# The output's products of a linear recurrence, placed one beat later in a table of beats

## The chip, the cores and the metric

The kernel runs on one core of a Trainium2 chip. The metric is the device time of one execution in microseconds (us). The time before is the median of three runs, 1679.01 us (1677.73 to 1679.11).

## The reference

All of it is float32, with 2048 tokens of width 512. The layer adds four blocks to a residual stream x, each on a layer norm of x:

```python
x = x + attention(layernorm(x))      # gated delta rule, 6 heads
x = x + ffn(layernorm(x))            # mixture of 32 experts, 4 per token, and a shared expert
x = x + recurrence(layernorm(x))     # 64 complex states
x = x + ffn(layernorm(x))            # the same weights again
```

The two blocks that the change touches are the recurrence and the shared expert and gate of the second mixture:

```python
Bu = x @ (gamma * B).T                       # complex, 64 states
h[t] = A * h[t-1] + Bu[t]                    # complex, over all tokens in order
y = Re(h) @ C_re.T - Im(h) @ C_im.T + D * x

shared = (silu(x @ shared_gate) * (x @ shared_up)) @ shared_down
scores = sigmoid(x @ gate_w.T)               # then groups, the top 4, weights, places
```

## The kernel before

The program is written by hand, one instruction queue per engine (TensorE, VectorE, ScalarE, GpSimd, SyncE), with semaphores between them; no scheduler reorders anything. The residual stream X stays on chip as 16 tiles of 128 tokens. The attention comes first, then the first mixture (`m = 0`), then the recurrence together with the second mixture (`m = 1`), then the second mixture's experts.

The part of concern is `mixture_beats` with `m = 1`. It has six **rounds** `s` = 0 to 5 of twelve **beats** `b`. Every engine walks the same table, and each does in a beat what its own functions `back`, `front`, `var`, `norm`, `shared` and `gate` say, in that order. What a round `s` of 1 to 4 holds:

- `back(n, b)`, n = s - 1: the recurrence on block n of 512 tokens (four tiles). In beats 0 and 1 TensorE makes the two input products u0 and u1 (four matmuls of 128x512 each, L1431). VectorE turns them by a table of angles (L1726), adds them (L1730), scans over the tokens (L1735) and makes one of the two products for the way back (L1738), GpSimd the other (L1774). In beats 3 to 6 TensorE makes the output products y0 to y3, one tile each, twelve matmuls of 128x128 (L1441 to L1443: D times the input, and the two halves of the output matrix), in two PSUM banks by turns. VectorE adds tile j into X one beat later and takes its moments (L1744 to L1748).
- `front(i)` in beats 0, 3, 6 and 9: one tile of the recurrence's next block is normalized. VectorE takes the moments of the tile after it and makes this tile's 1/std and -mean/std (L1699 to L1717); ScalarE writes the normalized tile (L1516); TensorE transposes it into PSUM bank 0 (four transposes, L1417); ScalarE copies bank 0 out (L1519). Round 4 has none, since there is no fifth block.
- `var` in beat 7 and `norm` in beats 8 to 11: the four tiles that the recurrence has just finished are normalized for the mixture. VectorE adds epsilon to the four variances (L1552), GpSimd raises them to the power -1/2 (L1768), VectorE writes the tile (L1560), SyncE stores it for the experts' gathers, TensorE transposes it into bank 0 (L1355), and ScalarE copies it out (L1488).
- `shared(r, b)`, r = s + 2: the shared expert on four tiles. In beats 0 to 7 TensorE makes one product each of gate or up (four matmuls of 128x512, L1376), ScalarE a tanh of every second one (L1495), VectorE two products with it (L1567, L1570). In beats 8 to 11 come the products with `shared_down` (L1384), and VectorE adds them into X (L1577).
- `gate`, in rounds 2 to 4 of this span: the gate of the four tiles of the round before. Its products are in beat 0 (L1397), and VectorE's chain for it follows: sigmoid, group maxima, top 4, masks, counts (L1598 to L1658) in beats 0 to 2, more in beats 5 to 8. GpSimd (L1782, L1783) and TensorE (L1403, L1404, L1410) have parts of it.

Within one beat the order on every engine is that of the loop: `back`, `front`, `var`, `norm`, `shared`, `gate`. Bank 0 is one buffer: `front` and `norm` share it, and each waits until ScalarE has copied out the one before:

```python
w.wait_ge(*A_FX.at("xl", i))     # front: the normalized tile is written
w.wait_ge(*bank0[0])             # front and norm: bank 0 has been copied out
```

y0 waits for both products of the way back, so for VectorE (`V_BK` "p") and GpSimd (`G_BK` "p").

Of the kernel before, what the change touches and what calls it, by code (L numbers as in the profile page):

```python
# [106 lines left out]
def program(nc, a, out):  # L107
    ctx = ExitStack()
    with ctx:
# [1121 lines left out]
        def gate_beat(m, n, step):  # L1231

            t = GATE_STEPS[step]
            if m == 0:
                if n == 3 and step in ("lg", "sc"):
                    return 3 + t
                return (0, 5.25, 10, 14.75)[n] + t + (0.5 if n == 0 and t >= 3 else 0)
            return 12 * (n + 2) + (t if n == 3 else 1.5 * t)

        def mixture_beats(m, var, norm, shared, gate, front, back, mine="", last=2):  # L1240

            events = sorted((gate_beat(m, n, step), n, step) for n in range(4) for step in mine.split() if step != "map" or n == 3)
            if m == 0:
                var(m, 3)
            for s in range(2) if m == 0 else range(6):
                r = s + 2 * m
                for b in range(12):
                    if m == 0 and s == 0 and b == last:
                        norm(m, NT - 1)
                    if m == 1 and 1 <= s < 5:  # L1250
                        back(s - 1, b)
                        if s < 4 and b % 3 == 0:
                            front(4 * s + b // 3)
                        if b == 7:
                            var(m, s - 1)
                        if b >= 8:
                            norm(m, 4 * (s - 1) + b - 8)
                    if s > 0 and b == 0:
                        shared(r - 1, 12)
                    shared(r, b)  # L1260
                    if m == 1 and s == 0 and b >= 8:
                        front(b - 8)
                    while events and events[0][0] < 12 * s + b + 1:
                        t, n, step = events.pop(0)
                        gate(4 * m + n, step)
            shared(r, 12)
# [22 lines left out]
        def sp_mixture(e, w, m):  # L1289
# [38 lines left out]
            else:  # L1328
# [12 lines left out]
                for n in range(4):  # L1341
                    e.dma_start(X[:, 4 * n:4 * n + 4, :], yd[512 * n:512 * n + 512, :].rearrange("(i p) n -> p i n", p=128)).then_inc(d_xi[n], 16)
            mixture_beats(m, idle, norm, shared, gate, idle, idle, "ld")
            expert_beats(m, idle, idle, down)

        def pe_mixture(e, w, m):
# [74 lines left out]
            def back(n, b):  # L1421
                u = n % 2
                if b < 2:
                    w.wait_ge(d_bw, 32)
                    w.wait_ge(*A_FT.at("xt", 4 * n + 3))
                    if n == 0:
                        w.wait_ge(*(A_BT.at("bt", E - 1), V_EX.at("h", E - 1))[b])
                    else:
                        w.wait_ge(*V_BK.at(f"x{2 + b}", n - 1))
                    for k in range(4):  # L1430
                        ins = e.matmul(PS[:, 1 + 2 * b, :], BW[:, b, k, :], xr[:, u, k, :], start=k == 0, stop=k == 3)  # L1431
                    ins.then_inc(*P_BK.did(f"u{b}", n))
                if 3 <= b < 7:
                    j = b - 3
                    bank, lt = 1 + 2 * (j % 2), slice(j * 128, j * 128 + 128)
                    w.wait_ge(*V_LI.at("d", 0))
                    w.wait_ge(*V_BK.at(f"x{j - 2}" if j > 1 else "p", n))
                    w.wait_ge(*G_BK.at("p", n))
                    for k in range(4):
                        y = PS[:, bank, k * 128:k * 128 + 128]  # L1440
                        e.matmul(y, xr[:, u, k, lt], dD[:, k, :], start=True, stop=False)  # L1441
                        e.matmul(y, pr[:, 0, lt], CWt[:, 0, k * 128:k * 128 + 128], start=False, stop=False)  # L1442
                        ins = e.matmul(y, pr[:, 1, lt], CWt[:, 1, k * 128:k * 128 + 128], start=False, stop=True)  # L1443
                    ins.then_inc(*P_BK.did(f"y{j}", n))
# [24 lines left out]
            def down(m, x):  # L1469
# [7 lines left out]
                ins.then_inc(*P_DN.did("d", y))  # L1477

            mixture_beats(m, idle, norm, shared, gate, front, back, "lg pos m0 m1 m2 m3")
            expert_beats(m, turn, hidden, down)  # L1480

        def act_mixture(e, w, m):
# [56 lines left out]
            if m == 0:  # L1539
                attention_done(w)  # L1540
            mixture_beats(m, idle, norm, shared, gate, front, idle, "sc")
            expert_beats(m, turn, hidden, down)

        def dve_mixture(e, w, m):
            def col(j):
                return LS[:, j:j + 1]
# [7 lines left out]
            def norm(m, i):  # L1554
                if i < NT:
                    q = NT * m + i
                    w.wait_ge(*G_NV.at("rstd", 3 + i // 4 if m else 2))
                    w.wait_ge(*P_NX.at("xt", q - NXN))
                    w.wait_ge(*d_xn[q % NXN].at("out", q // NXN - 1))
                    e.tensor_scalar(XN[:, q % NXN, :], X[:, i, :], bmv[:, i, 0:1], rstd[:, i:i + 1], ALU.subtract, ALU.mult).then_inc(*V_NX.did("xn", q))  # L1560
# [158 lines left out]
            def back(n, b):  # L1719
                u, ns = n % 2, slice(n * 512, n * 512 + 512)  # L1720
                if b in (1, 2):
                    j = b - 1
                    w.wait_ge(*P_BK.at(f"u{j}", n))
                    w.wait_ge(d_rot, 32)
                    w.wait_ge(*V_BK.at("r", n - 1))
                    e.scalar_tensor_tensor(bu[:, j, :], PS[:, 1 + 2 * j, :], col(3 + j), (Ct, St)[j][:, ns], ALU.mult, ALU.mult).then_inc(*V_BK.did(f"u{j}", n))  # L1726
                if b == 2:
                    w.wait_ge(*V_BK.at("u1", n))
                    w.wait_ge(*V_BK.at("g", n - 1))
                    e.tensor_tensor(rr[:, :], bu[:, 0, :], bu[:, 1, :], ALU.add).then_inc(*V_BK.did("r", n))  # L1730
                    w.wait_ge(*V_BK.at("r", n))
                    w.wait_ge(*V_BK.at("p", n - 2))
                    w.wait_ge(*G_BK.at("p", n - 2))
                    init = 0.0 if n == 0 else gst[:, 1 - u, 511:512]
                    e.tensor_tensor_scan(gst[:, u, :], col(2).to_broadcast([128, 512]), rr[:, :], init, ALU.mult, ALU.add).then_inc(*V_BK.did("g", n))  # L1735
                    w.wait_ge(*V_BK.at("g", n))
                    w.wait_ge(*P_BK.at("y3", n - 1))
                    e.tensor_tensor(pr[:, 0, :], gst[:, u, :], Ct[:, ns], ALU.mult).then_inc(*V_BK.did("p", n))  # L1738
                if 4 <= b < 8:
                    j = b - 4  # L1740
                    i = 4 * n + j
                    w.wait_ge(*P_BK.at(f"y{j}", n))
                    w.wait_ge(*A_FX.at("xl", i))
                    e.tensor_tensor(X[:, i, :], X[:, i, :], PS[:, 1 + 2 * (j % 2), :], ALU.add).then_inc(*V_BK.did(f"x{j}", n))  # L1744
                    w.wait_ge(*V_BK.at(f"x{j}", n))
                    e.bn_stats(bst[:, i, :], X[:, i, :]).then_inc(*V_BK.did(f"s{j}", n))
                    w.wait_ge(*V_BK.at(f"s{j}", n))
                    e.bn_aggr(bmv[:, i, :], bst[:, i, :]).then_inc(*V_BK.did(f"a{j}", n))  # L1748
# [10 lines left out]
            if m == 0:  # L1759
                attention_done(w)  # L1760
            mixture_beats(m, var, norm, shared, gate, front, back, "p1 p2 p3 p4 p6 p7 o0 o1 o2 o3 add map", 0)
            expert_beats(m, idle, hidden, idle)

# [135 lines left out]
```

## Time and profile before

| | us |
|---|---|
| median of three runs | 1679.01 |
| the profiled execution, its own time | 1669.1 |
| its span, first to last instruction | 1667.3 |
| TensorE busy | 1539.4 |
| VectorE busy | 857.7 |
| GpSimd busy | 620.4 |
| ScalarE busy | 486.9 |
| rounds 1 to 4, about 1119.5 to 1406.3 | 286.8 |

The rounds can be told in the trace by their first input product (L1431): 1119.5, 1184.6, 1260.6 and 1335.7 us. PE is TensorE's matmul, DVE is VectorE, ACT is ScalarE, POOL is GpSimd. A float32 matmul of the program has two records in the trace, so the four matmuls of a shared product are eight records there. A row of the timeline merges neighbours of one kind; its second number is the time from the first one's start to the last one's end, and ends of matmuls are modelled, so the pitch of the work is read from start to start. What stands in brackets is how long the engine stood idle ahead of the row, and what ended the wait.

### The profile page before, as it was taken

To read this page: it belongs to the slowest core of one execution; us is meant where nothing else is said; L and a number is where in the kernel's file an instruction comes from. 1 tells how busy PE (TensorE), PEld (TensorE's weight loads), DVE (VectorE), ACT (ScalarE), POOL (GpSimd) and SP (SyncE) were. 2 spreads that over 40 slices of the span, in tenths; PEclk is the share of its full clock that TensorE was granted. 3 is DMA by queue.
4 is the path that set the end of the run, shared out by engine and by line. 5 is a ranking of instruction groups with operands and counts; after the bars stand their busy time and mean duration, and the time that the engine had idled before them with its cause. 6 is when DMAs were issued, how large, how long until landed. Compare 5 with 4: busy or idle time off the path is not lost.

```text
span 1667.3 us, 23705 instructions
## 1 busy us (share of the span) xinstructions
PE 1539.4 (92%) x8656; PEld 1105.2 (66%) x8656; DVE 857.7 (51%) x2372; ACT 486.9 (29%) x940; POOL 620.4 (37%) x1394
## 2 busy tenths in 40 slices
PE   5879999999999997989999999989999999999995
PEld 4657777777777775765558877545465655588774
DVE  4567888888887875545861111133454454411110
ACT  3544444444453442211002222122232200022221
POOL 1055666666665666520133434300010101334343
PEclk9879999999999998889999999999999999999998
DMA  7010010110110113114317998420000103479972
GB/s 260 8 28 23 20 40 20 26 33 20 26 33 20 26 26 97 45 56 176 115 32 220 301 285 276 131 101 7 19 26 26 40 12 120 160 241 292 287 247 59
DMA packets 132116, 165.91 MB, mean 100 GB/s; under 512 B 56886, under 2 KB 59446, under 8 KB 131744
## 3 DMA queue, kind: packets, MB, share of 16 engines
q1 hardware_dynamic: 111520, 144.30, 26.2%
q0 software_dynamic: 14336, 9.80, 3.3%
q10 hardware_dynamic: 6144, 10.29, 1.8%
q8 instruction: 69, 1.13, 0.3%
q14 instruction: 47, 0.39, 0.1%
HBM read 149.33 MB, written 38.80 MB: 113 GB/s over the span
## 4 chain that ended last, share of the span: by engine, by line
PE 23%; DMA 19%; issue 4%; DVE 4%; ACT 3%; POOL 1%; POOLq 0%; ACTq 0%; DVEq 0%
PE PS L1376 10%; DMA out_dram<-OB,slot 10%; DMA moe_out<-OB,slot 9%; PE PS L1384 5%; ACT OB L1537 2%; PE PS L1410 1%; PE PS L1466 1%; PE PS L1397 1%; PE PS L1431 1%; PE PS L1441 1%; PE PS L1442 1%; PE PS L1443 1%; PE PS L1417 0%; PE PS L646 0%; DMA Bf<-moe_in,slot 0%
## 5 line engine op out<-in xcount | busy, mean ns | idle before, releaser
L1466 PE MATMUL PS<-BT,W 128*128 128x128 f32 x2048 | 241.2, 277 | 0.9 <-ACT BT L1525 0.9
L1466 PEld LDWEIGHTS PS<-BT,W 128*128 128x128 f32 x2048 | 235.5, 193 | 2.7 <-ACT BT L1525 1.6
L480 PE MATMUL PS<-XB,W 128*128 128x256 f32 x768 | 204.7, 417 | 16.9 <-ACT GT L726 8.9
L1197 POOL TENSOR_TENSOR ut<-uu,nn 96x60 f32<-96x60 f32 (+24 forms) x496 | 152.8, 308 | 175.5 <-DMA uu<-in_unit_dram 141.0
L1754 DVE SCALAR_TENSOR_TENSOR eth<-eth,PS 128x256 f32<-128x256 f32 x64 | 26.9, 421 | 320.0 <-ACT eth L1531 320.0
L480 PEld LDWEIGHTS PS<-XB,W 128*128 128x128 f32 x768 | 151.9, 207 | 44.2 <-ACT XB L684 6.8
L1376 PE MATMUL PS<-XNT,SW 128*128 128x512 f32 x384 | 171.8, 598 | 2.1 <-ACT OB L1537 2.1
L1199 POOL TENSOR_TENSOR uu<-uu,ut 96x60 f32<-96x60 f32 (+24 forms) x496 | 158.3, 319 | 38.9
L886 DVE SCALAR_TENSOR_TENSOR cacc<-raw,CW,cacc 128x256 f32<-128x256 f32 x288 | 121.4, 489 | 30.4 <-ACT cacc L709 17.8
L1376 PEld LDWEIGHTS PS<-XNT,SW 128*128 128x128 f32 x384 | 71.8, 192 | 84.3 <-issue 81.1
L1476 PE MATMUL PS<-W,hT 128*128 128x512 f32 x256 | 120.1, 593 | 0.0
L1384 PE MATMUL PS<-SD,shT 128*128 128x512 f32 x256 | 116.9, 603 | 0.0
L1537 ACT ACTIVATE OB<-PS,smap 128x512 f32<-128x512 f32 x64 | 44.0, 687 | 187.4 <-DMA out_dram<-OB,slot 87.9
L646 PE MATMUL PS<-WO,gs 128*128 128x512 f32 x192 | 95.4, 622 | 0.0
L619 PE MATMUL PS<-Wg,XB 128*128 128x384 f32 x256 | 90.6, 498 | 4.7 <-DVE o L1027 4.5
L1809 POOL DMA_INDIRECT out_dram<-OB,slot x32 | 50.6, 1582 | 116.6 <-ACT OB L1537 67.7
L1809 POOL DMA_INDIRECT moe_out<-OB,slot x32 | 50.6, 1582 | 115.6 <-ACT OB L1537 72.8
L1495 ACT ACTIVATE sth<-PS 128x512 f32<-128x512 f32 x32 | 19.1, 597 | 251.8 <-PE PS L1376 251.8
L1782 POOL TENSOR_TENSOR oe<-oh,CON 128x128 f32<-128x128 f32 x32 | 17.7, 554 | 184.3 <-DVE wk L1677 184.3
L1384 PEld LDWEIGHTS PS<-SD,shT 128*128 128x128 f32 x256 | 47.6, 194 | 50.3 <-issue 50.3
L1788 POOL DMA_INDIRECT Bf<-moe_in,slot x64 | 67.0, 1046 | 32.9 <-issue 17.7
L1774 POOL TENSOR_TENSOR W<-W 128x512 f32<-128x512 f32 x4 | 7.1, 1773 | 180.2 <-DVE W L1735 180.2
(282 smaller groups left out, 2598.6 us busy)
## 6 DMA issues: line engine op xcount, KB each, us to landing
W<-in_w_dram SPq DMA_DIRECT2D x64, 1024.0 KB, 6.6
W<-in_w_dram SPq DMA_DIRECT2D x64, 512.0 KB, 7.5
nn<-blocks SPq DMA_DIRECT2D x16, 384.0 KB
moe_in<-XN SPq DMA_DIRECT2D x17, 256.0 KB, 2.3
moe_out<-X SPq DMA_DIRECT2D x16, 256.0 KB, 2.6
X<-moe_out SPq DMA_DIRECT2D x4, 1024.0 KB, 9.1
out_dram<-X SPq DMA_DIRECT2D x16, 256.0 KB, 2.0
moe_in<-XN ACTq DMA_DIRECT2D x15, 256.0 KB, 2.3
```

What stands on the lines that cost most here:

```text
L480: ins = e.matmul(PS[:, PBANK[p], v * TB:v * TB + TB], W[:, k, ct * 128:ct * 128 + 128], XB[:, B % 3, k, :], start=k == 0, stop=k == 3)
L619: ins = e.matmul(PS[:, bank, 0:384], XB[:, x3, k, cs], Wg[:, k, 384 * gr:384 * gr + 384], start=k == 0, stop=k == 3)
L646: ins = e.matmul(PS[:, 5, :], gs[:, h, :], WO[:, h, :], start=h == 0, stop=h == 5)
L886: e.scalar_tensor_tensor(cacc[:, n % 2, v, :], raw[:, v, j:j + TB], CW[:, 2 * c + v, j:j + 1], cacc[:, n % 2, v, :], ALU.mult, ALU.add).th ...
L1197: e.tensor_tensor(t, uu[0:NP, 0:r, s:s + 1].to_broadcast([NP, r, c]), nn[0:NP, s:s + 1, s + 1:BK].to_broadcast([NP, r, c]), ALU.mult).then ...
L1199: e.tensor_tensor(uu[0:NP, 0:r, s + 1:BK], uu[0:NP, 0:r, s + 1:BK], t, ALU.add).then_inc(*G_SOL.did(f"a{s}", ch))
L1376: ins = e.matmul(PS[:, bank, :], SW[:, j, k, f * 128:f * 128 + 128], xntc(n * 512, n * 512 + 512)[:, k, :], start=k == 0, stop=k == 3)
L1384: ins = e.matmul(PS[:, 4 + tl, :], shT[:, f, tl * 128:tl * 128 + 128], SD[:, f, :], start=f == 0, stop=f == 3)
L1466: ins = e.matmul(PS[:, bank, f * 128:f * 128 + 128], W13[:, y % NW, k, f * 128:f * 128 + 128], BT[:, x % 2, k, :], start=k == 0, stop=k == 3)
L1476: ins = e.matmul(PS[:, 4 + x % 2, :], hT[:, x % 2, k, :], W2[:, y % NW, k, :], start=k == 0, stop=k == 1)
L1537: e.activation(OB[:, y % NOB, :], PS[:, 4 + x % 2, :], ACT.Copy, scale=wslot[:, x:x + 1]).then_inc(*A_OB.did("ob", y))
L1809: e.indirect_dma_start(out=ymix[m], out_offset=bass.IndirectOffsetOnAxis(ap=slot[:, x:x + 1], axis=0), in_=OB[:, y % NOB, :], in_offset=No ...
```

## The change

Three things move by one beat, in every round of the recurrence: the output products y0 to y3 from beats 3 to 6 to beats 4 to 7, their sums into X from beats 4 to 7 to beats 5 to 8, and the variance and norms from beats 7 and 8 to 11 to beats 8 and 9 to 11. The last beat then holds two norms. `front` and `shared` stay in their beats. Nothing is added or left out.

```diff
-                        if b == 7:
+                        if b == 8:
                             var(m, s - 1)
-                        if b >= 8:
-                            norm(m, 4 * (s - 1) + b - 8)
+                        if b >= 9:
+                            norm(m, 4 * (s - 1) + b - 9)
+                        if b == 11:
+                            norm(m, 4 * (s - 1) + 3)
...
-                if 3 <= b < 7:
-                    j = b - 3
+                if 4 <= b < 8:
+                    j = b - 4
...
-                if 4 <= b < 8:
-                    j = b - 4
+                if 5 <= b < 9:
+                    j = b - 5
```

The lines of the changed program are two higher than before from there on (L1376 becomes L1378). In the listings of order below, `W` stands for the buffers that the recurrence shares with the experts' weights, and a count is in matmuls of the program.

TensorE in round 2, from the second input product (L1431) to y0 (L1441 to L1443) and what follows it, before:

```order
L1431 MATMUL PS<-W 128x512 x4
L1376 MATMUL PS<-XNT,SW 128x512 x8
L1441 MATMUL PS<-dD,W 128x128
L1442 MATMUL PS<-W 128x128
L1443 MATMUL PS<-W 128x128
...
L1417 MATMUL PS<-CON,W 128x128 x4
L1376 MATMUL PS<-XNT,SW 128x512 x4
```

and after:

```order
L1433 MATMUL PS<-W 128x512 x4
L1378 MATMUL PS<-XNT,SW 128x512 x8
L1419 MATMUL PS<-CON,W 128x128 x4
L1378 MATMUL PS<-XNT,SW 128x512 x4
L1443 MATMUL PS<-dD,W 128x128
L1444 MATMUL PS<-W 128x128
L1445 MATMUL PS<-W 128x128
```

The transposes of `front`'s second tile (L1417, now L1419) and a third shared product now stand between the second shared product and y0.

TensorE at the end of round 2, from the last shared product (L1376) over the norms (L1355) and `front`'s fourth tile (L1417), before:

```order
L1376 MATMUL PS<-XNT,SW 128x512 x8
L1355 MATMUL PS<-CON,XN 128x128 x4
L1384 MATMUL PS<-SD,shT 128x512 x3
L1410 MATMUL PS<-oe,onepos 128x64 x4
L1417 MATMUL PS<-CON,W 128x128 x4
L1355 MATMUL PS<-CON,XN 128x128 x4
...
L1355 MATMUL PS<-CON,XN 128x128 x4
L1384 MATMUL PS<-SD,shT 128x512 x4
```

and after:

```order
L1378 MATMUL PS<-XNT,SW 128x512 x4
L1386 MATMUL PS<-SD,shT 128x512 x3
L1412 MATMUL PS<-oe,onepos 128x64 x4
L1419 MATMUL PS<-CON,W 128x128 x4
L1357 MATMUL PS<-CON,XN 128x128 x4
...
L1357 MATMUL PS<-CON,XN 128x128 x8
L1386 MATMUL PS<-SD,shT 128x512 x4
```

No norm stands ahead of the fourth tile's transposes any more, and the last two norms stand side by side (x8).

VectorE in round 2, from the first steps of the next way back (L1738) to the second tile's -mean/std (L1717) and the first sum (L1744), before:

```order
L1738 TENSOR_TENSOR W<-W 128x512
L1567 SCALAR_TENSOR_TENSOR sth<-sth,PS 128x512
L1570 TENSOR_TENSOR shT<-sth,PS 128x512
L1646 TENSOR_TENSOR msk<-oh 128x128
...
L1658 TENSOR_TENSOR cum<-cum,msk 128x32 x4
L1699 BN_STATS bst<-X 128x6
L1701 BN_AGGR bmv<-bst 128x2
L1715 RECIPROCAL rstd<-rstd 128x1
L1717 SCALAR_TENSOR_TENSOR nmr<-bmv,rstd 128x1
L1744 TENSOR_TENSOR X<-X,PS 128x512
L1746 BN_STATS bst<-X 128x6
```

and after:

```order
L1740 TENSOR_TENSOR W<-W 128x512
L1569 SCALAR_TENSOR_TENSOR sth<-sth,PS 128x512
L1572 TENSOR_TENSOR shT<-sth,PS 128x512
L1648 TENSOR_TENSOR msk<-oh 128x128
...
L1660 TENSOR_TENSOR cum<-cum,msk 128x32 x4
L1701 BN_STATS bst<-X 128x6
L1703 BN_AGGR bmv<-bst 128x2
L1717 RECIPROCAL rstd<-rstd 128x1
L1719 SCALAR_TENSOR_TENSOR nmr<-bmv,rstd 128x1
L1569 SCALAR_TENSOR_TENSOR sth<-sth,PS 128x512
L1572 TENSOR_TENSOR shT<-sth,PS 128x512
L1746 TENSOR_TENSOR X<-X,PS 128x512
```

Up to the second tile's -mean/std the order is the same; the sum moves behind the next pair of shared-expert products.

## Rows read from the trace of the kernel before

**Rows 1.** The page: busy time and share of each engine, and the chain's shares.

```profile
PE 1539.4 (92%) x8656; PEld 1105.2 (66%) x8656; DVE 857.7 (51%) x2372; ACT 486.9 (29%) x940; POOL 620.4 (37%) x1394
...
PE 23%; DMA 19%; issue 4%; DVE 4%; ACT 3%; POOL 1%; POOLq 0%; ACTq 0%; DVEq 0%
```

**Rows 2.** Waits of PE in rounds 1 to 4: total us, times, longest.

```profile
PE PS L1441 <- POOL W L1774: 7.0, 3, 2.3
PE PS L1417 <- ACT W L1516: 4.6, 7, 1.0
PE PS L1355 <- ACT W L1519: 2.3, 3, 0.8
```

**Rows 3.** Timeline of PE, round 2: start, us, instruction, [idle before, releaser].

```profile
1198.92 7.03 PE L1376 MATMUL PS<-XNT,SW 128*128 128x512 f32 x16
1208.28 0.46 PE L1441 MATMUL PS<-dD,W 128*128 128x128 f32 x2 [2.33 <-POOL W L1774]
...
1212.09 0.66 PE L1417 MATMUL PS<-CON,W 128*128 128x128 f32 x4 [0.90 <-ACT W L1516]
...
1216.02 0.38 PE L1441 MATMUL PS<-dD,W 128*128 128x128 f32 x2
...
1218.70 3.60 PE L1376 MATMUL PS<-XNT,SW 128*128 128x512 f32 x8
```

**Rows 4.** Timeline of DVE, round 2.

```profile
1195.92 0.23 DVE L1598 TENSOR_SCALAR sc<-sc 128x128 f32<-128x128 f32 x1 [10.41 <-ACT sc L1502]
...
1203.49 0.75 DVE L1726 SCALAR_TENSOR_TENSOR W<-PS,LS,W 128x512 f32<-128x512 f32 x1
...
1209.26 0.87 DVE L1658 TENSOR_TENSOR cum<-cum,msk 128x32 f32<-128x32 f32 x4
...
1211.03 0.16 DVE L1717 SCALAR_TENSOR_TENSOR nmr<-bmv,rstd 128x1 f32<-128x1 f32 x1
```

**Rows 5.** Timeline of ACT: the second tile, rounds 1 and 2.

```profile
1137.07 0.81 ACT L1516 ACTIVATE W<-X,nmr,rstd 128x512 f32<-128x512 f32 x1
...
1211.22 0.81 ACT L1516 ACTIVATE W<-X,nmr,rstd 128x512 f32<-128x512 f32 x1
```

**Rows 6.** Timeline of PE: y0 in round 1, y0 and second tile in 3, y0 in 4.

```profile
1137.17 0.39 PE L1441 MATMUL PS<-dD,W 128*128 128x128 f32 x2
...
1284.21 0.46 PE L1441 MATMUL PS<-dD,W 128*128 128x128 f32 x2 [2.33 <-POOL W L1774]
...
1288.08 0.66 PE L1417 MATMUL PS<-CON,W 128*128 128x128 f32 x4 [0.95 <-ACT W L1516]
...
1358.97 0.46 PE L1441 MATMUL PS<-dD,W 128*128 128x128 f32 x2 [2.33 <-POOL W L1774]
```

**Rows 7.** Timeline of PE: end of round 1, and the fourth tile in round 3.

```profile
1166.47 0.60 PE L1355 MATMUL PS<-CON,XN 128*128 128x128 f32 x4
1166.91 2.74 PE L1384 MATMUL PS<-SD,shT 128*128 128x512 f32 x6
1170.67 0.66 PE L1417 MATMUL PS<-CON,W 128*128 128x128 f32 x4 [1.02 <-ACT W L1516]
1172.11 0.63 PE L1355 MATMUL PS<-CON,XN 128*128 128x128 f32 x4 [0.78 <-ACT W L1519]
...
1319.22 0.66 PE L1417 MATMUL PS<-CON,W 128*128 128x128 f32 x4
```

**Rows 8.** Windows: stretch, us, busy time per engine, granted clock (PEclk), DMA.

```profile
1098.00:1103.00 5.00, 0.11 (x2) 0.10 (x2) 3.82 (x16) 2.58 (x4) 0.00 (x0) 0.85 0.00 0
1103.00:1108.40 5.40, 5.40 (x10) 2.71 (x11) 1.17 (x5) 1.48 (x3) 0.00 (x0) 0.50 0.00 0
1205.00:1208.40 3.40, 1.07 (x4) 0.27 (x3) 3.33 (x5) 0.00 (x0) 1.78 (x1) 1.00 0.00 0
```

**Rows 9.** Timeline of PE ahead of the rounds, at the first block's first tiles.

```profile
1095.28 2.74 PE L1384 MATMUL PS<-SD,shT 128*128 128x512 f32 x6
1102.91 1.11 PE L1417 MATMUL PS<-CON,W 128*128 128x128 f32 x4 [4.89 <-ACT W L1516]
1103.82 5.00 PE L1384 MATMUL PS<-SD,shT 128*128 128x512 f32 x6
```

## The prediction

> **What bounds the kernel now.** I read the page's busy line and chain first. TensorE is busy for 92% of the span and leads the chain that ended last, so time that it stands idle in the middle of the kernel is time of the kernel, unless something else is later still [rows 1]. The change touches the four rounds of the recurrence alone, so the second view is TensorE's waits there. Three groups matter: the first output product y0 waited for GpSimd's product three times, 7.0 us in all; the transposes of the recurrence's own normalized tiles (L1417) waited for ScalarE seven times, 4.6 us; the transposes of the next mixture's normalized tiles (L1355) three times, 2.3 us [rows 2]. The reader is to see that the first group is what the change aims at, and that the second stands right behind it in the same queue.
>
> The third view is the timeline of round 2. TensorE ends the second shared product at 1198.92 + 7.03 = 1205.95, stands 2.33 us, runs y0 from 1208.28, stands again for 0.90 us, and starts the transposes of that round's second tile at 1212.09 [rows 3]. The block of twelve output products takes 1218.70 - 1216.02 = 2.68 us of issue where nothing holds it [rows 3]. Why the tile is late is seen on VectorE: from the sigmoid of the gate at 1195.92 it works without a pause worth naming through the gate's steps, the recurrence's scan and the gate's masks and counts, and writes the second tile's -mean/std at 1211.03 [rows 4]. ScalarE then makes the tile from 1211.22, for 0.81 us, and 0.06 us later TensorE starts [rows 3, 5]. None of these VectorE instructions waits for y0, and in the change they stand in the same order. **So 1212.09 is a date that VectorE sets, and not TensorE.**
>
> **The change part by part.** In rounds 1 to 3 the order is now: two shared products, the second tile's transposes, the third shared product, y0. The third shared product is meant to cover the wait for GpSimd, but in rounds 1 to 3 the transposes stand ahead of it, and they wait for VectorE's later date.
>
> *Rounds 2 and 3.* TensorE reaches the transposes at 1205.95 and stands until 1212.09, 6.1 us in one piece; in round 3 it is 1288.08 - (1284.21 - 2.33) = 6.2 us [rows 3, 6]. Before, the 2.7 us of y0 lay inside that stretch; now they come behind the third shared product, where y0 waits for nothing. Up to the end of that product nothing moves, and from there on TensorE is behind by y0's 2.7 us. It stays behind by one block of output products until the fourth is done: pairs of blocks and shared products alternate as before, so the third tile's transposes have the shared product of beat 5 and one block just ahead of them in both orders, and their wait stays. That is +2.7 us in each of the two rounds.
>
> *Round 1.* There is no gate work on VectorE and y0 did not wait: it started at 1137.17, when the second shared product ended [rows 6]. The tile is done at 1137.07 + 0.81 = 1137.88 on ScalarE [rows 5], so with the same 0.06 us the transposes now wait 0.8 us: +0.8 us.
>
> *Round 4.* It has no tiles of a next block, so y0 stands behind the third shared product as intended. GpSimd released it at 1358.97, 2.33 us after the second shared product; the third takes 7.03 / 2 = 3.5 us and covers it [rows 3, 6]. With 0.1 us of a slower start (0.46 against 0.38 us [rows 3, 6]) that is -2.4 us.
>
> *Sums into X and variance.* The sums go one beat on with the products, each still a beat behind its product. Their VectorE work (three instructions) is neither more nor less. The last sum now ends beside the last shared pair, and its power on GpSimd beside the tanh, so I cost the move at nothing; if that cover were gone, the first norm would be late. GpSimd now does the power behind the gate's second and third pair of products rather than ahead of them, and still ahead of the fourth, which TensorE asks for two beats later. ScalarE and SP keep their order, and the stores of the tiles leave in the same order, a beat later, long before the gathers that read them.
>
> *Norms.* In beat 8 a norm's four transposes (0.44 us from 1166.47 to 1166.91) no longer stand ahead of the fourth tile's transposes, which already waited for ScalarE until 1170.67 [rows 7]. That date comes from the tanh behind the last shared product, so the wait grows by 0.4 us in rounds 1 to 3 (in round 3 it stood at 1319.22 with the copy just done [rows 7]). The norm that follows the fourth tile is now the first and not the second, and waits for the same copy out of the one bank, 0.78 us, as before [rows 7]. In the last beat two norms stand back to back: the second waits for the copy of the first out of that bank. No row shows two norms in a row; a transposed tile followed by a norm is the same chain, and it cost 0.78 us [rows 7]. Bounds: nothing (had ScalarE copied before TensorE asked) and the 1.02 us of the longest wait there; I take 0.8 us, in all four rounds.
>
> *The clock.* The longest wait in these rounds was 2.33 us, and the granted clock stayed at 1.00 (2.4 GHz) around it [rows 8]. A wait of 6.1 us is new. The nearest row is just ahead of these rounds: after 4.89 us of idle time the granted clock was 0.50 (1.2 GHz) until 1108.4, six records of a product took 5.00 us where 2.74 us is usual, and four transposes 1.11 us where 0.66 us is usual [rows 3, 8, 9]. That is 2.26 + 0.45 = 2.7 us lost behind the wait, and everything behind it waits for TensorE. I take 2.7 us for rounds 2 and 3 each. Bounds: nothing, if the clock stays, and 3.4 us: the low stretch was 5.4 us behind the wait plus some 1.5 us within it (0.85 over 5 us), 6.9 us, and were all of it behind the wait, half of it would be lost [rows 8].
>
> The Trainium skill, page "TensorE: Matmul & The Clock Gate", section "What's actually happening", says of modelling that the price of a clock that has to rise again is below 1% of a typical kernel's span and is not to be fitted. By that rule the sum would be 8.2 us and the time 1687.2 us; the trace agrees on the size (5.4 us are 0.3% of the span) but shows that it is more than can be left out here.
>
> **The sum.** Round 1: 0.8 + 0.4 + 0.8 = 2.0. Rounds 2 and 3: 2.7 + 0.4 + 0.8 = 3.9 each. Round 4: -2.4 + 0.8 = -1.6. Together 8.2 us, with the clock 8.2 + 5.4 = 13.6 us. The profiled execution took 1669.1 us, so it would become 1682.7 us; the runs shown have a median of 1679.0 us, 9.9 us above it. Nothing touched here is known to make up those 9.9 us, so I put the 13.6 us on the median: **1692.6 us**, 0.8% slower. What follows, round 5 and the experts, starts from round 4's end and is moved as a whole.
>
> **The rivals.** *The clock holds, or its price is small.* For it: three waits of 2.33 us cost no clock. Against it: 4.89 us did [rows 8, 9]. Time: 1679.0 + 8.2 = 1687.2 us.
>
> *The second tile is ready when asked, so the kernel gets faster.* Then nothing takes the place of the wait. Rounds 2 and 3 each save 6.1 - 2.7 = 3.4 us (both of their waits), round 1 loses nothing at the tile, round 4 saves 2.4 us; the norms still cost 3 x 0.4 + 4 x 0.8 = 4.4 us. That is -4.8 us, 1674.2 us. It decides at the tile's wait in rounds 2 and 3: with 2.4 us of it each, gain and loss cancel. For it: only that VectorE's queue might be handed out otherwise than the rows show. Against it: the tile came 6.1 us after TensorE would ask, and VectorE was never idle for long before it [rows 3, 4].
>
> *Something between,* a tile that is 1 to 4 us late: within 3.4 us of before, 1679 us.
>
> **How the numbers follow.** Forecast 0.78, the clock holding 0.12, between 0.05, faster 0.05. 0.2% of the time, about what a measurement of this kernel tells from no change, is 3.4 us; both of the first two lie above it. So slower 0.90, same 0.05, faster 0.05. The range takes in the forecast and the held clock: from 1687.2 less the 1.3 us by which the lowest run lay under the median, 1686, to 8.2 + 2 x 3.4 = 15.0 us with up to 3 us for another short loss of clock where the 1.5 and 0.8 us waits of beat 9 now follow each other, 1697.
>
> **What would show it.** In the profile after: y0 with no wait for GpSimd in any round; L1417's successor with waits of about 6 us behind ScalarE in rounds 2 and 3, 0.8 us in round 1; a granted clock at half behind the two long waits; one new wait of 0.8 us between two norms at the end of each round; the norms' waits 3.1 us more. Wrong would be: waits of the second tile under 3 us (VectorE reached it sooner), a clock of 1.00 throughout (then 1687), a wait of the first norm for GpSimd's power (the sums were not covered), or a round 5 or experts that give time back.

## The result, and the profile after

The changed kernel has a median of 1697.1 us over 20 runs, against 1678.5 us over 20 runs of the kernel before. The ratio is 1.0099, with a 95% interval of 1.0070 to 1.0129: **slower by 16.6 us** (11.7 to 21.7 us on 1678.5 us). It is less than the 18.6 us between the two medians because it is taken over the faster runs alone, those within 1.5% of the kernel's fastest (13 of the 20 after, 17 before). The forecast was 13.6 us more, 1692.6 us.

Single executions of either kernel scatter by more than 1% (before: 1665.7 to 1702.9 us), and as far as the profiles show it lies outside the part that the change touches: one kernel profiled twice, further down, repeated its four rounds to 0.1 us. So the profiles are compared by the four rounds alone. These are the windows of the changed kernel from one round's first input product to the next one's, and the last to round 5's first shared product (stretch, us, TensorE's busy time, granted clock, DMA):

```profile
1130.33:1197.68 67.35, 63.40 (x240) 1.00 0.04 16
1197.68:1282.17 84.49, 75.25 (x310) 0.94 0.06 22
1282.17:1362.91 80.74, 72.24 (x310) 0.96 0.07 26
1362.91:1431.86 68.95, 68.17 (x293) 1.00 0.08 31
sum 301.53, PE 279.07; mean PE 69.77
```

and the same windows of the kernel before:

```profile
1119.49:1184.61 65.12, 63.00 (x240) 1.00 0.04 17
1184.61:1260.55 75.94, 70.83 (x310) 1.00 0.07 25
1260.55:1335.73 75.18, 70.81 (x309) 1.00 0.08 29
1335.73:1406.29 70.56, 68.23 (x293) 1.00 0.08 30
```

The rounds became longer by 2.2, 8.5 and 5.6 us and shorter by 1.6 us, 14.7 us together, against 2.0, 6.6, 6.6 and -1.6 us, 13.6 us, in the prediction's sum. What follows took 261.1 us after and 261.0 us before. What precedes differs by 10.8 us between these two executions, and no instruction there was changed.

TensorE's waits in the changed kernel from 1119 to 1425 us (who waited for whom, us in total, times, longest), which answer to [rows 2]:

```profile
PE PS L1419 <- ACT W L1518: 17.0, 9, 6.2
PE PS L1357 <- ACT W L1521: 2.3, 3, 0.8
PE PS L1357 <- ACT XNT L1490: 2.3, 3, 0.8
```

The wait of y0 for GpSimd (7.0 us) is gone from the list. The transposes of the recurrence's tiles (now L1419) waited 17.0 us instead of 4.6 us, and a group that was not there, a norm behind a norm (L1357 behind L1490), waited three times 0.8 us (a fourth, of round 4, comes at 1428 us, just outside this list). TensorE's timeline of round 2 answers to [rows 3]:

```profile
1212.00 7.03 PE L1378 MATMUL PS<-XNT,SW 128*128 128x512 f32 x16
1225.15 1.12 PE L1419 MATMUL PS<-CON,W 128*128 128x128 f32 x4 [6.13 <-ACT W L1518]
1226.06 5.95 PE L1378 MATMUL PS<-XNT,SW 128*128 128x512 f32 x8
1231.85 0.39 PE L1443 MATMUL PS<-dD,W 128*128 128x128 f32 x2
...
1234.53 3.60 PE L1378 MATMUL PS<-XNT,SW 128*128 128x512 f32 x8
```

The second tile's transposes stand in front of the third shared product and wait 6.13 us in one piece. y0 comes behind both and waits for nothing. The transposes took 1.12 us and the shared product 5.95 us, where 0.66 us (behind a wait) and 3.60 us are usual: the clock was down. The same places in rounds 1 and 3, and y0 in round 4, answer to [rows 6]:

```profile
1148.78 0.66 PE L1419 MATMUL PS<-CON,W 128*128 128x128 f32 x4 [0.61 <-ACT W L1518]
...
1309.70 1.11 PE L1419 MATMUL PS<-CON,W 128*128 128x128 f32 x4 [6.19 <-ACT W L1518]
1310.60 4.65 PE L1378 MATMUL PS<-XNT,SW 128*128 128x512 f32 x8
...
1387.08 0.39 PE L1443 MATMUL PS<-dD,W 128*128 128x128 f32 x2
```

VectorE's and ScalarE's rows for the same tile answer to [rows 4] and [rows 5]:

```profile
1208.99 0.23 DVE L1600 TENSOR_SCALAR sc<-sc 128x128 f32<-128x128 f32 x1 [10.41 <-ACT sc L1504]
...
1224.09 0.16 DVE L1719 SCALAR_TENSOR_TENSOR nmr<-bmv,rstd 128x1 f32<-128x1 f32 x1
```

```profile
1224.29 0.81 ACT L1518 ACTIVATE W<-X,nmr,rstd 128x512 f32<-128x512 f32 x1
```

From the gate's first step to the tile's -mean/std VectorE took 1224.09 - 1208.99 = 15.10 us; before it was 1211.03 - 1195.92 = 15.11 us. Whether TensorE works or waits meanwhile is the same to it. The windows of the three stretches at half clock inside the rounds (here with all engines; 0.50 is the granted clock):

```profile
1223.90:1230.80 6.90, 5.65 (x10) 2.94 (x11) 0.32 (x3) 2.94 (x4) 0.00 (x0) 0.51 0.00 0
1264.90:1268.30 3.40, 3.40 (x6) 1.34 (x5) 0.00 (x0) 0.34 (x1) 0.00 (x0) 0.50 0.25 93
1305.90:1312.70 6.80, 3.00 (x7) 1.92 (x8) 2.62 (x12) 2.89 (x4) 0.00 (x0) 0.50 0.00 0
```

The first and third follow the 6 us waits of rounds 2 and 3, the second the two short waits at the end of round 2:

```profile
1262.54 0.66 PE L1419 MATMUL PS<-CON,W 128*128 128x128 f32 x4 [1.23 <-ACT W L1518]
1263.97 0.63 PE L1357 MATMUL PS<-CON,XN 128*128 128x128 f32 x4 [0.78 <-ACT W L1521]
1264.44 4.44 PE L1386 MATMUL PS<-SD,shT 128*128 128x512 f32 x6
...
1278.27 0.63 PE L1357 MATMUL PS<-CON,XN 128*128 128x128 f32 x4 [0.78 <-ACT XNT L1490]
```

At half clock, half of the time that TensorE worked there was lost: (5.65 + 3.40 + 3.00) / 2 = 6.0 us of the 14.7 us. The rows say the same. Behind the wait of round 2 the transposes and the shared product took 0.46 and 2.35 us more than usual, 2.8 us; behind that of round 3 0.45 and 1.05 us, 1.5 us; and the products behind the short waits took 4.44 us instead of 2.74 us, 1.7 us.

### The profile page after: what moved, and what is told of

Read it like the earlier page. It is cut to its first block, busy times and chain, and to the rows that moved or that the text cites. A ratio compares the mean times of both kernels' runs of the same rounds, so it can differ in the third digit from the quotient of the medians.

```text
span 1693.0 us, 23705 instructions
## 1 busy us (share of the span) xinstructions
PE 1549.5 (92%) x8656; PEld 1110.7 (66%) x8656; DVE 860.1 (51%) x2372; ACT 487.0 (29%) x940; POOL 619.2 (37%) x1394
## 4 chain that ended last, share of the span: by engine, by line
DMA 31%; PE 30%; POOL 20%; issue 6%; DVE 5%; ACT 4%; SPq 3%; POOLq 0%; ACTq 0%; DVEq 0%
PE PS L1378 11%; DMA moe_out<-OB,slot 10%; DMA out_dram<-OB,slot 10%; POOL uu L1199 10%; POOL ut L1197 9%; PE PS L1386 6%; DMA uu<-in_unit_dram 6%; DMA inverses<-uu 4%; ACT OB L1539 2%; SPq L444 2%; DMA blocks<-NTm 2%; PE PS L480 1%; PE PS L1412 1%; SPq L431 1%; PE PS L1433 1%
## 5 line engine op out<-in xcount | busy, mean ns | idle before, releaser
L1378 PE MATMUL PS<-XNT,SW 128*128 128x512 f32 x384 | 173.9, 603 | 1.4 <-ACT OB L1539 1.4
L1378 PEld LDWEIGHTS PS<-XNT,SW 128*128 128x128 f32 x384 | 72.6, 195 | 83.6 <-issue 81.1
L1811 POOL DMA_INDIRECT out_dram<-OB,slot x32 | 50.6, 1582 | 115.1 <-ACT OB L1539 79.1
```

The source lines that it names most:

```text
L1378: ins = e.matmul(PS[:, bank, :], SW[:, j, k, f * 128:f * 128 + 128], xntc(n * 512, n * 512 + 512)[:, k, :], start=k == 0, stop=k == 3)
L1811: e.indirect_dma_start(out=ymix[m], out_offset=bass.IndirectOffsetOnAxis(ap=slot[:, x:x + 1], axis=0), in_=OB[:, y % NOB, :], in_offset=No ...
```

## The experiments

The theory: VectorE sets the date of the second tile, its transposes now stand in front of the product that should cover y0's wait, the long wait costs the clock as well, and two norms in a row cost 0.8 us a round. The main rival: the products one beat on are late in themselves (sums, variance, norms), or the clock has no part in it. Every experiment was read by its rounds in the profile.

### TensorE kept busy while the tile is late

On the changed kernel; 24 matmuls are added, whose result the transposes overwrite:

```diff
             def front(i):
-                w.wait_ge(*A_FX.at("xl", i))
                 w.wait_ge(*bank0[0])
+                if i in (9, 13):
+                    for k in range(24):
+                        e.matmul(PS[:, 0, 0:64], ident, ident[:, 0:64], start=True, stop=True)
+                w.wait_ge(*A_FX.at("xl", i))
```

> The changed kernel, but ahead of the second tile's transposes in rounds 2 and 3 TensorE makes 24 matmuls of 128x64 into bank 0 (some 5.3 us by 0.22 us each; the transposes overwrite them), so it is busy while the tile is late. Nothing else moves. Measured by the length of rounds 1 to 4 in the profile: 286.8 us before, 301.5 us in the changed kernel (67.4, 84.5, 80.7, 68.9), since single executions scatter by about 1%. My theory: the date of the tile stays where VectorE sets it, and the clock no longer falls there, so rounds 2 and 3 come to 79.8 and 79.1 us and the four to 295.2 us (up to 1.7 us more where a short wait elsewhere still costs the clock). Rival, that the clock's price is not in it and TensorE's work is late for another reason: 301.5 us or, since work is added, more.

Measured 298.1 us, 1.2 us above the most that was expected (296.9 us). TensorE's timeline in round 2, and the windows of the rounds:

```profile
1217.32 5.47 PE L1419 MATMUL PS<-CON 128*128 128x64 f32 x48
1222.62 0.61 PE L1422 MATMUL PS<-CON,W 128*128 128x128 f32 x4
1223.07 3.60 PE L1378 MATMUL PS<-XNT,SW 128*128 128x512 f32 x8
```

```profile
1125.48:1194.44 68.96, 64.74 (x240) 0.98 0.04 16
1194.44:1275.23 80.79, 77.50 (x357) 0.98 0.06 23
1275.23:1354.62 79.39, 76.02 (x357) 1.00 0.07 27
1354.62:1423.58 68.96, 68.18 (x294) 1.00 0.08 31
```

With 5.3 us of useless work in each of rounds 2 and 3 the four rounds became 3.4 us shorter. Behind the filled waits the transposes and the shared product ran at their usual 0.61 and 3.60 us. Round 3, without any half clock, came to 79.4 us, where 79.1 us was expected. Round 1 had one short fall (0.98), where the changed kernel had none: the two short waits of beat 9 cost the clock here in round 1 and there in round 2. Round 2 had one too, in another place: right behind the gate's products of 128x32, with no wait ahead, the second input product took 5.38 us instead of 3.68 us. Together they make most of the 2.9 us above 295.2 us. So the clock's price behind the long waits is shown, and what is left of the loss in rounds 2 and 3 is the late tile itself.

### The norms alone

On the kernel before:

```diff
-                        if b == 7:
+                        if b == 8:
                             var(m, s - 1)
-                        if b >= 8:
-                            norm(m, 4 * (s - 1) + b - 8)
+                        if b >= 9:
+                            norm(m, 4 * (s - 1) + b - 9)
+                        if b == 11:
+                            norm(m, 4 * (s - 1) + 3)
```

> The kernel before with the variance and the norms alone moved one beat on (two norms in the last beat); the output products and their sums stay in beats 3 to 6 and 4 to 7. My theory: 0.4 us more wait at the fourth tile in rounds 1 to 3 and 0.8 us between the two last norms in all four, so 286.8 + 1.3 + 3.1 = 291.2 us for rounds 1 to 4. Rival, that the norms move for nothing and the whole loss is the tile's wait: 286.8 us.

Measured 294.1 us, 7.3 us more than before, so the norms do not move for nothing. TensorE's timeline at the end of round 1 shows both costs, as [rows 7] did for the kernel before:

```profile
1180.36 0.66 PE L1419 MATMUL PS<-CON,W 128*128 128x128 f32 x4 [1.46 <-ACT W L1518]
1181.79 0.69 PE L1357 MATMUL PS<-CON,XN 128*128 128x128 f32 x4 [0.78 <-ACT W L1521]
1182.28 4.42 PE L1386 MATMUL PS<-SD,shT 128*128 128x512 f32 x6
...
1193.50 0.63 PE L1357 MATMUL PS<-CON,XN 128*128 128x128 f32 x4 [0.78 <-ACT XNT L1490]
```

The fourth tile waits 1.46 us (1.02 before), the second norm of the last beat 0.78 us (nothing before): over the rounds 3 x 0.44 + 4 x 0.78 = 4.4 us, as expected. The products behind the first pair took 4.42 us instead of 2.74 us: the short waits cost the clock in round 1, some 1.7 us that the expectation did not have. A second half-clock stretch began at the end of y0's 2.3 us wait in round 3, though none of the three such waits in the rounds of the kernel before had cost the clock. y0's three waits were there as before (6.9 us).

### The gate's masks behind the tile

On the changed kernel, in VectorE's part of the table alone:

```diff
-            return 12 * (n + 2) + (t if n == 3 else 1.5 * t)
+            return 12 * (n + 2) + (t if n == 3 else 3.1 if step == "p4" else 1.5 * t)
```

> The changed kernel, with VectorE's masks and counts of the gate (1.8 us from 1208.24 to 1210.05 in the trace of before) put behind the second tile's -mean/std in rounds 2 to 4. My theory: VectorE sets the tile's date, so the tile comes 1.8 us sooner and TensorE's wait in rounds 2 and 3 falls from 6.1 and 6.2 us to 4.3 and 4.4 us; rounds 1 to 4 come to 301.5 - 3.6 = 297.9 us, up to 3 us off by where the clock falls. Rival, that the date is set by something on TensorE or ScalarE: waits of 6.1 us and 301.5 us as before.

Measured 298.5 us. TensorE's timeline in round 2:

```profile
1228.48 1.12 PE L1419 MATMUL PS<-CON,W 128*128 128x128 f32 x4 [4.33 <-ACT W L1518]
1229.38 4.81 PE L1378 MATMUL PS<-XNT,SW 128*128 128x512 f32 x8
```

The wait is 4.33 us in both rounds, 1.8 us less, just what was taken off VectorE's queue ahead of the tile. The date is VectorE's. The clock still fell, behind both of these waits and behind the short ones of rounds 1 and 2.

### The tile in beat 4

On the changed kernel, for all engines:

```diff
+TILE_BEATS = (0, 4, 6, 9)
...
-                        if s < 4 and b % 3 == 0:
-                            front(4 * s + b // 3)
+                        if s < 4 and b in TILE_BEATS:
+                            front(4 * s + TILE_BEATS.index(b))
```

> The changed kernel, with the second tile of the next block normalized and transposed in beat 4 and not in beat 3, on all engines: TensorE then has the third shared product and y0 ahead of its transposes. My theory: y0 waits for nothing, and the transposes wait 0.5 us behind ScalarE, whose tanh of the third shared product and table load now stand ahead of the tile; no 6 us wait, no half clock. Round 1 66.9 us, round 2 75.9 - 3.0 + 1.2 = 74.2, round 3 73.5, round 4 69.0, together 283.5 us against 286.8 us before. Rival, that the products one beat on are slow in themselves (sums, variance, norms), with the tile only one of several waits: over 290 us.

Measured 285.3 us. The windows of its rounds:

```profile
1127.33:1196.09 68.76, 65.09 (x240) 0.98 0.04 16
1196.09:1270.30 74.21, 70.78 (x310) 1.00 0.07 26
1270.30:1343.70 73.40, 70.76 (x309) 1.00 0.08 29
1343.70:1412.66 68.96, 68.18 (x294) 1.00 0.08 31
```

Rounds 2 to 4 came to 74.2, 73.4 and 69.0 us, as expected to a tenth. Round 1 took 1.9 us more than expected, with the half clock behind the two short waits. The second tile's transposes waited 0.32 us, where 0.5 us was expected. Moving this one tile behind the third shared product and y0 takes 16.2 us off the changed kernel, more than the whole change cost, and makes the rounds 1.5 us shorter than before. The products one beat on are not slow in themselves.

### The last norm behind its beat's products

On the changed kernel, the second norm of beat 11 stands behind `shared(r, b)`:

```diff
-                        if b == 11:
-                            norm(m, 4 * (s - 1) + 3)
                     if s > 0 and b == 0:
                         shared(r - 1, 12)
                     shared(r, b)
+                    if m == 1 and 1 <= s < 5 and b == 11:
+                        norm(m, 4 * (s - 1) + 3)
```

> The changed kernel with the second norm of the last beat put behind that beat's products of the shared expert, on all engines. My theory: the 0.8 us wait between two norms at the end of rounds 1 to 3 goes (2.3 us); in round 4 it stays, now ahead of round 5's first shared product, which needs that tile. The long waits of the second tile and their clock are untouched, 6.1 and 6.2 us. Rounds 1 to 4 about 301.5 - 2.3 = 299.2 us, give or take 1.7 us for a half clock more or less. Rival, that the wait is TensorE's own pace between two groups of transposes: it shows up again, 301.5 us.

Measured 301.5 us, outside what was expected (297.5 to 300.9 us) and at the rival's time, so by its time it decides nothing. By its waits it does: the group of a norm behind a norm is gone in rounds 1 to 3. Four half-clock stretches hid the 2.3 us. One is in round 4, which had none in the changed kernel, right behind the gate's products. And behind the wait of 6.18 us in round 3 the shared product took 5.98 us, where in the changed kernel it took 4.65 us behind 6.19 us. From the list of waits:

```profile
PE PS L1357 <- ACT W L1521: 2.3, 3, 0.8
...
PE PS L1378 <- ACT XNTl L1490: 0.7, 1, 0.7
```

These are the only two groups of TensorE's waits there that have to do with norms: the first norm behind the fourth tile, as before, and round 5's first shared product behind the last norm of round 4.

### All tiles early

With the last norm moved as above and `TILE_BEATS = (0, 4, 6, 7)`, and then `(0, 5, 6, 7)`:

> The changed kernel with the tiles of the next block in beats 0, 4, 6 and 7 and not 0, 3, 6 and 9, and the second norm of the last beat behind its products. My theory: the second tile as in the run before with beat 4; the fourth is made ahead of the last tanh, from inputs that are long there, so its wait of 1.2 to 1.5 us goes, with the 0.8 us of the norm behind it, and the pair that cost the clock in round 1. Round 1 63.9 us, round 2 71.4, round 3 71.3, round 4 69.0: 275.6 us against 286.8 us before. Rival, that VectorE is then late with the sums and the gate's parts in beats 6 to 8, so TensorE waits for the power or the places: over 280 us.

> As the run with beats 0, 4, 6 and 7, but with the second tile in beat 5. My theory: the 0.5 us wait for ScalarE's table load in beat 4 goes too, in rounds 1 to 3, so about 1.5 us less than with beat 4, 274 us. Rival, that the wait only moves to the third tile, one beat behind it: the same as with beat 4 within 0.5 us.

Measured 280.9 and 277.6 us. The first is the time of its rival (over 280 us), but no wait for the power or the places, which was to cause it, is among TensorE's waits. The waits did nearly what was expected: the fourth tile's wait and the norms' are gone with either table. The recurrence's tiles wait for 0.32 us twice in each of rounds 1 to 3 with beats 4, 6 and 7, and once with 5, 6 and 7, so 1.0 us was won there and not 1.5 us. Yet rounds 2 to 4 missed by 1.2 to 2.8 us with beats 4, 6 and 7, and all four together by 3.6 us with 5, 6 and 7. In both the granted clock fell once in each of rounds 2 to 4, with no wait at all ahead of it. TensorE's timeline in round 2 with beats 5, 6 and 7:

```profile
1199.54 3.60 PE L1379 MATMUL PS<-XNT,SW 128*128 128x512 f32 x8
1202.97 3.65 PE L1400 MATMUL PS<-GW,XNT 128*128 128x32 f32 x32
1206.46 5.38 PE L1434 MATMUL PS<-W 128*128 128x512 f32 x8
```

and its windows (us, TensorE's busy time, granted clock):

```profile
1203.20:1206.60 3.40, 3.40 (x32) 1.00 0.00 0
1206.60:1210.00 3.40, 3.40 (x6) 0.51 0.02 5
```

TensorE was busy throughout, but with the gate's products of 128x32, and the second input product behind them took 5.38 us where 3.68 us is usual. Whether that piece or the time itself makes the clock fall was put to the test below.

### The early tiles timed, and the gate's products in two pieces

The version with beats 5, 6 and 7, timed:

> The kernel of the run with tiles in beats 5, 6 and 7 again, now timed. Rounds 1 to 4 took 277.6 us there against 286.8 us before, three half-clock stretches of 3.4 us among them. My theory: nothing outside the rounds changes, so the time falls by 9.2 us on 1678.5 us, ratio 0.9945. Rival, that the experts or the loads behind the rounds give it back: ratio 1.000.

Measured a ratio of 0.9972 (0.9913 to 1.0032): the forecast 0.9945 lies within, but so does no change. Its rounds took 277.6 us again, with the same three falls; that the whole kernel is faster for it is not shown.

Then the same with the gate's products of rounds 2 to 4 in two pieces on TensorE, two tiles ahead of the first shared product and two behind it:

```diff
             def shared(r, b):
                 n = r % 4
+                if b == 0 and 3 < r < 7:
...
+                    for i in range(4 * n, 4 * n + 2):
+                        logits(i)
...
-                    for i in range(4 * n, 4 * n + 4):
-                        for k in range(4):
-                            ins = e.matmul(PS[:, 2, i % 4 * E:i % 4 * E + E], xntc(i * 128, i * 128 + 128)[:, k, :], GW[:, k, :], start=k == 0, stop=k == 3)
+                    for i in range(4 * n + (2 if 3 < r < 7 else 0), 4 * n + 4):
+                        ins = logits(i)
```

`logits(i)` holds the four products of one tile, as they were.

> The same kernel with the gate's products of rounds 2 to 4 (32 records of 128x32, 3.5 us in one piece) split: two tiles ahead of the round's first shared product and two behind it. In the run with beats 5, 6 and 7 the clock fell to half right behind this piece in rounds 2 to 4, with no wait ahead of it. My theory: the split takes these falls away, 1.7 us in each of the three rounds, so rounds 1 to 4 come to 277.6 - 5.1 = 272.5 us and the ratio to 0.991. Rival, that the falls come from elsewhere, by the time of day and not by this work: three half-clock stretches again, 277.6 us.

Measured a ratio of **0.9916** (0.9878 to 0.9953), a median of 1669.4 us against 1682.7 us. The windows of its rounds:

```profile
1136.92:1200.06 63.14, 62.80 (x240) 1.00 0.05 17
1200.06:1270.34 70.28, 69.96 (x310) 1.00 0.07 27
1270.34:1340.63 70.29, 69.97 (x311) 1.00 0.08 31
1340.63:1409.47 68.84, 68.15 (x294) 1.00 0.08 31
sum 272.55, PE 270.88; mean PE 67.72
```

The clock holds in all four rounds, and they come to the 272.5 us expected. 286.8 - 272.6 = 14.2 us is 0.8% of the time, which is the ratio measured. So this version is shown to be faster than the kernel before. That it is faster than the one with whole pieces is shown by the rounds alone (272.6 against 277.6 us), since the intervals of the two ratios overlap. Round 5 still has its gate's products in one piece, and was left so; in this profile the clock fell there, to 0.50 from 1415.9 to 1422.7 us, from within that piece on.

## Why the prediction was right

*The wait moves from y0 to the tile.* Right, and shown from two sides: the wait was 6.13 and 6.19 us (6.1 and 6.2 us forecast), it shrank by 1.8 us when 1.8 us of masks were taken from ahead of the tile on VectorE, and 0.3 us of it was left when the tile went to beat 4. In round 1 the tile waited 0.6 us instead of 0.8 us.

*y0 in rounds 2 and 3 comes 2.7 us later, and 2.4 us are won in round 4.* Right. Round 4 became shorter by 1.6 us, which is what 2.4 us less 0.8 us gives.

*The norms.* Right: 0.4 us more at the fourth tile (1.46 against 1.02 us in round 1, 1.23 against 0.79 us in round 2), 0.8 us between two norms, in the changed kernel and with the norms moved alone. The sums, the variance and the power cost nothing, as forecast: VectorE had waited four times, 2.0 us in all, for GpSimd's power before, and in the changed kernel no such wait is left among its waits.

*The clock.* Right that it falls. That the sum comes so near, 6.0 us lost against 5.4 us forecast, is in part luck, since it was parted otherwise. The term took 2.7 us for each long wait. Behind that of round 2 the loss was 2.8 us, behind that of round 3 1.5 us, since there the clock fell sooner and spent 3.8 us of its half-speed time in the wait. The 1.7 us that were only in the upper bound, for the pair of short waits in beat 9, did come, in round 2. With these, round 2 adds up to 3.9 + 2.8 + 1.7 = 8.4 us of the 8.5 us measured, and round 3 to 3.9 + 1.5 = 5.4 us of 5.6 us. That is the term mis-sized, and with it the sum: 14.7 us in the profiles against 13.6 us.

One row could not size it. The wait of 4.89 us ahead of the rounds, from which the 2.7 us were read, cost only 1.7 us in the profile of the changed kernel (transposes of 1.12 us, a product of 3.97 us), and with the last norm moved the waits of 6.13 and 6.18 us cost 2.8 us each. The same wait cost between 1.5 and 2.8 us from one execution to the next.

The Trainium skill, page "TensorE: Matmul & The Clock Gate", section "What's actually happening", puts the penalty of the clock's ramp, for modelling, below 1% of a typical kernel's span, and advises against fitting it to a count of slow matmuls. The trace agrees on the size (6.0 us are 0.4% of the span), but here they are two fifths of what the change did.

*The median.* 1697.1 us stands at the upper end of the range of 1686 to 1697 us, to within 0.1 us, and 4.5 us above the forecast. 1.1 us of that is the sum. The rest is not settled: the interval of the ratio reaches from 11.7 to 21.7 us, and the executions scatter by more than that. That the median did not land beyond the range is luck as much as working. The 0.2% named as what a measurement can tell was too fine: the three runs shown agreed within 1.4 us, but 20 runs spread over 37 us.

The rivals: that the clock holds fell with the windows at half clock. That the tile is ready when asked, or 1 to 4 us late, fell with the waits of 6.13 and 6.19 us.

## What to carry to other kernels

To hide a wait behind other work in a fixed order, look at what stands between: the cover must be ahead of every instruction of the same queue that waits for the same late engine, and moving one item past the cover can put another in front of it. An engine's date that does not move when you move its reader (here 15.1 us of VectorE's work behind the gate) says where the wait will turn up next. TensorE's waits of 4.3 to 6.2 us here cost their length and, behind it, a stretch at half clock, which a filler of useless matmuls showed directly; what that stretch costs differs from one execution to the next.

## What had not been expected

The granted clock also fell to half with no wait at all. Behind 32 records of 128x32, in which TensorE was busy without a gap, it was 0.51 for 3.4 us, in rounds 2, 3 and 4 of both executions with tiles in beats 5, 6 and 7, and with the piece cut in two all three falls were gone. In the profile of the kernel before the same piece cost nothing: its window, 1190.4 to 1197.2 us, was at 1.00. Over all eleven profiles there are 41 whole pieces in rounds 2 to 5. The clock fell in or right behind 15 of them, among them all nine of rounds 2 to 4 in the three executions with a tile in beat 7, and not at the other 26. So the cut fits what was seen, but with one profile of it, that the cut and not the changed place in time took the falls away is not shown.

Short waits are no surer: 1.46 us and 0.78 us close together cost the clock in round 1 in five of the six runs that had them there (filled wait, norms alone, masks, beat 4, last norm), and in the sixth, the changed kernel, it was the pair of round 2 instead. Single waits of 2 to 3 us went either way as well. In the kernel before, the three of 2.33 us in the rounds cost nothing, but behind one of 2.09 us ahead of them, which ended at 1069.44 us, the granted clock was 0.51 from 1070.9 to 1074.3 us.

The scatter of single executions was the other: the rounds began between 1117 and 1137 us after the start in these profiles, and what follows them took 259 to 273 us, while the rounds themselves repeated to 0.1 us (277.62 and 277.58 us for one kernel in two executions). Where a change touches a known stretch, that stretch in the profile tells it far better than the time of the run.
